# A transformer layer on one core: warm-up operand, causal masks, weight splits, twelve transposes of squares and two normalised tiles change their engine or place

**Profiler page.** How to read it: one execution, slowest core, us unless ns; L and a number is a source line. 1 busy time by engine, 2 the same in 40 slices (tenths; PEclk the granted TensorE clock), 3 DMA queues, 4 the chain that set the end, 5 groups by cost and what they waited for, 6 DMA issues and landing times.

```text
span 649.7 us, 10204 instructions
## 1 busy us (share of the span) xinstructions
PE 634.4 (98%) x3228; PEld 530.3 (82%) x3228; DVE 511.0 (79%) x986; ACT 429.2 (66%) x526; POOL 91.9 (14%) x118
## 2 busy tenths in 40 slices
PE   8999999999999999999999999999999999999994
PEld 5887888888888888888888667888888888888883
DVE  3558999989999899998999986666666666666675
ACT  6599999899888998989977464333333333333333
POOL 1224212222222212222021310000000000000001
PEclk9999999999999999999999999999999999999998
DMA  7032121101211021110020100111111111111101
GB/s 258 1 98 66 66 66 35 33 6 62 66 34 33 2 66 34 34 34 1 34 84 1 33 10 25 55 48 48 42 47 46 43 48 48 48 48 48 48 26 65
DMA packets 25606, 30.72 MB, mean 47 GB/s; under 512 B 7392, under 2 KB 21856, under 8 KB 25568
## 3 DMA queue, kind: packets, MB, share of 16 engines
q1 hardware_dynamic: 25008, 29.86, 15.2%
q10 hardware_dynamic: 560, 0.39, 0.2%
HBM read 29.13 MB, written 1.12 MB: 47 GB/s over the span
## 4 chain that ended last, share of the span: by engine, by line
PE 89%; DVE 5%; ACT 2%; issue 2%; POOL 1%; DVEq 0%; ACTq 0%; POOLq 0%
PE psum_attn L1399 64%; PE psum_attn L1670 20%; PE psum_attn L1445 4%; DVE res L1056 1%; DVE prob_sum L1009 1%; DVE prob_lo L923 1%; DVE stats L1226 1%; POOL rstd L585 1%; PE psum_attn L1395 1%; ACT capped L678 0%; ACT v_all L811 0%; ACT k_norm L811 0%; DVE key_sum L1036 0%; ACT prob L700 0%; PE psum_attn L1463 0%
## 5 line engine op out<-in xcount | busy, mean ns | idle before, releaser
L858 ACT ACTIVATE capped<-psum_attn,b 128x1024 f32<-128x1024 f32 x44 | 49.1, 1117 | 147.2 <-PE psum_attn L1399 147.2
L1264 DVE TENSOR_TENSOR qT_lo<-prob,qT_hi 128x1024 fp32r<-128x1024 f32 x43 | 52.7, 1226 | 75.7 <-ACT qT_hi L867 75.7
L1399 PE MATMUL psum_attn<-x_hi,wq_hi 128*128 128x512 f32 x244 | 96.0, 393 | 0.3 <-ACT capped L847 0.3
L1399 PE MATMUL psum_attn<-x_hi,wq_lo 128*128 128x512 f32 x244 | 95.4, 391 | 0.0
L1399 PE MATMUL psum_attn<-x_lo,wq_hi 128*128 128x512 f32 x244 | 95.4, 391 | 0.0
L700 ACT ACTIVATE prob<-capped 128x1024 f32<-128x1024 f32 (+1 forms) x80 | 77.8, 972 | 10.0 <-DVE prob_sum L1009 2.8
L678 ACT ACTIVATE capped<-psum_attn 128x1024 f32<-128x1024 f32 (+1 forms) x80 | 75.1, 939 | 7.9 <-PE psum_attn L1399 7.1
L1670 PE MATMUL psum_attn<-qT_hi,wq_hi 128*128 128x512 f32 x184 | 72.9, 396 | 0.6 <-DVE qT_lo L923 0.6
L1670 PE MATMUL psum_attn<-qT_lo,wq_hi 128*128 128x512 f32 x184 | 72.7, 395 | 0.0
L1670 PE MATMUL psum_attn<-qT_hi,wq_lo 128*128 128x512 f32 x184 | 72.5, 394 | 0.0
L923 DVE TENSOR_TENSOR prob_lo<-prob,prob_hi 128x1024 fp32r<-128x1024 f32 (+1 forms) x59 | 67.8, 1149 | 4.3 <-ACT prob_hi L710 4.2
(11 more groups left out here) (170 smaller groups left out, 1374.6 us busy)
## 6 DMA issues: line engine op xcount, KB each, us to landing
wq_raw<-in_w SPq DMA_DIRECT2D x92, 128.0 KB, 2.0
rinv_all<-rinv SPq DMA_DIRECT2D x16, 512.0 KB, 4.0
wq_raw<-in_wq SPq DMA_DIRECT2D x4, 512.0 KB, 5.0
wo_raw<-in_wo SPq DMA_DIRECT2D x4, 512.0 KB, 4.4
prob_sum<-in_xT SPq DMA_DIRECT2D x2, 512.0 KB, 4.5
res<-in_x SPq DMA_DIRECT2D x1, 1024.0 KB, 10.0
oT_lo<-rinv SPq DMA_DIRECT2D x2, 512.0 KB, 3.8
capped<-in_wkv SPq DMA_DIRECT2D x1, 512.0 KB, 6.6
```

What stands on the lines that cost most here:

```text
L858: nc.scalar.activation(hidden[:, s, :], slot[s], ACT.Relu, bias=bias).then_inc(relu_done.sem, 1)
L1264: nc.vector.tensor_tensor(h_lo[:, s, :], gated[:, s, :], f32(h_hi[:, s, :]), ALU.subtract).then_inc(h_split.sem, 1)
L1399: mm = nc.tensor.matmul(out, stationary, moving, start=first and j == 0, stop=final and j == len(passes) - 1, skip_group_check=True)
```

**Timings so far.**

| | before |
|---|---|
| median of three runs | 650.81 us |
| profiled execution | 651.51 us, span 649.7 us |
| PE busy | 634.4 us (98%) |
| DVE busy | 511.0 us (79%) |
| ACT busy | 429.2 us (66%) |
| POOL busy | 91.9 us (14%) |

**Computes.**

```python
# x: (1, 1024, 256); 16 query heads of 128, 4 key/value heads
q, k = rmsnorm(x @ wq.T, q_gamma), rmsnorm(x @ wk.T, k_gamma)      # per head of 128
v = x @ wv.T
attn = 50.0 * tanh(q @ k.T * 128 ** -0.5 / 50.0)
attn = softmax(where(causal, -inf, attn))
x = layernorm(x + (attn @ v) @ wo.T)
shared = mean over 2 experts of relu(x @ sw1 + sb1) @ sw2 + sb2    # hidden 176
gates  = top 6 of 32 of softmax(x @ router_w + router_b), scaled to sum 1
routed = sum over 32 experts of gate * (relu(x @ rw1 + rb1) @ rw2 + rb2)
out = layernorm(x + shared + routed)
```

**Modification.**

- The seven warm-up matmuls on the identity (made by POOL) become nine on a block of zeros that DVE's first instruction writes.
- The causal masks of head 15, which DVE added from a table, are made by POOL as in all other heads; the table and its making go.
- The splits of the first expert weights (`mixed`, `w1`, `w2`; `hi` on ACT, `lo` on POOL) are issued earlier: from head 15's steps 0 to 2 to head 14's steps 3 and 4 and head 15's step 0.
- In the first layernorm DVE normalises tiles 2 and 3 (of 8) in place of ACT; the second is shared out as before.
- In heads 2 to 13, the first block's squares of head h+2 are transposed in step 1 behind the transposes of the sums of probabilities, not ahead of the step's weighing; DVE sums them in step 2 behind `sum_keys`, not in step 1.

```diff
-NORM_ACT = (6, 6)
+NORM_ACT = ((0, 1, 4, 5), (0, 1, 2, 3, 4, 5))
+NORM_DVE = tuple(tuple(i for i in range(NT) if i not in tiles) for tiles in NORM_ACT)
...
         @block.gpsimd
-            nc.gpsimd.memset(causal[:], 0.0).then_inc(consts.sem, 1)
...
-            nc.gpsimd.affine_select(out=causal[:], in_=causal[:], compare_op=ALU.is_ge, fill=MASKED, base=0,
-                                    pattern=[[0, 2], [1, P]], channel_multiplier=-1).then_inc(mask_made.sem, 1)
...
-            for n in range(STEPS - NSTEP):
+            for n in range(STEPS):
                 h, i = divmod(n, NSTEP)
-                if n + 2 < STEPS - NSTEP and masks_of(n + 2):
+                if n + 2 < STEPS and masks_of(n + 2):
                     mask(n + 2)
+                if h == H - 2 and i == 3:
+                    mixed_lo_part()
+                if h == H - 2 and i == 4:
+                    for step in range(NWHOLE):
+                        w1_lo_part(step)
+                if h == H - 1 and i == 0:
+                    for step in range(NWHOLE):
+                        w2_lo_part(step)
...
         @block.scalar
-                if h == H - 1 and i == 0:
+                if h == H - 2 and i == 3:
                     mixed_hi_part()
-                if h == H - 1 and i == 1:
+                if h == H - 2 and i == 4:
                     for step in range(NWHOLE):
                         w1_hi_part(step)
-                if h == H - 1 and i == 2:
+                if h == H - 1 and i == 0:
                     for step in range(NWHOLE):
                         w2_hi_part(step)
...
         @block.vector
+            nc.vector.memset(q_square[:, 0:P], 0.0).then_inc(zeroed.sem, 1)
...
-                    if h + 2 < H:
+                    if h < 2:
                         square_sum(nth(h + 2), 0, early_ps)
...
                     if h >= 1:
                         sum_keys(h - 1, 1)
+                    if 2 <= h < H - 2:
+                        square_sum(nth(h + 2), 0, early_ps)
                     add(n, 0)
...
-                    if h == H - 2:
-                        dve.wait_ge(mask_made.sem, mask_made.at(0))
-                        mask(n + 2)
...
             add(n)
-            mask(n + 3)
             residual(H - 2, 0, 0)
             add(n + 1)
-            mask(n + 4)
             residual(H - 2, 0, 1)
...
             statistics(0, 0)
             add(STEPS - 3)
             residual(H - 2, 1, 0)
+            normalise(0, 0, x1)
             add(STEPS - 2)
...
         @block.tensor
-            pe.wait_ge(consts.sem, consts.at(3))
-            for _ in range(7):
-                nc.tensor.matmul(psum[:, 7, 0:P], ident[:], ident[:], start=True, stop=True)
+            pe.wait_ge(zeroed.sem, zeroed.at(0))
+            for _ in range(9):
+                nc.tensor.matmul(psum[:, 7, 0:P], q_square[:, 0:P], q_square[:, 0:P], start=True, stop=True)
+            pe.wait_ge(consts.sem, consts.at(2))
...
-                if i == 1 and h + 2 < H:
+                if i == 1 and h < 2:
                     pe.wait_ge(q_copied.sem, q_copied.at(NB * nth(h + 2)))
                     turn_squares(nth(h + 2), 0, early_ps)
...
                     turn_sums(h - 1, 1, late_ps)
+                if i == 1 and 2 <= h < H - 2:
+                    pe.wait_ge(q_copied.sem, q_copied.at(NB * nth(h + 2)))
+                    turn_squares(nth(h + 2), 0, early_ps)
```

More of the change, by code:

```diff
@@ L219, in layer @@
         gammas = sb("gammas", [P, 2])
-        causal = sb("causal", [P, 2, P])
         q_square = sb("q_square", [P, T])
@@ L310, in layer @@
         wq_in, wo_in = signal("wq_in", unit=16), signal("wo_in", unit=16)
-        consts, mask_made = signal("consts"), signal("mask_made")
+        consts, zeroed = signal("consts"), signal("zeroed")
         q_projected, q_squared, q_copied = signal("q_projected"), signal("q_squared"), signal("q_copied")
@@ L334, in layer @@
                                                  signal("weighted"))
-        masked, last_masked = signal("masked"), signal("last_masked")
+        masked = signal("masked")
         added = signal("added")
@@ L519, in _ @@
             sp.dma_start(out[:, 0:HALF, :], result[:, 0:HALF, :]).then_inc(stored.sem, 16)
-            sp.wait_ge(normed[1][1].sem, normed[1][1].value(0, NT - NORM_ACT[1] - 1))
-            sp.dma_start(out[:, NORM_ACT[1]:, :], result[:, NORM_ACT[1]:, :]).then_inc(stored.sem, 16)
+            sp.wait_ge(normed[1][1].sem, normed[1][1].value(0, len(NORM_DVE[1]) - 1))
+            sp.dma_start(out[:, NORM_DVE[1][0]:, :], result[:, NORM_DVE[1][0]:, :]).then_inc(stored.sem, 16)
             sp.wait_ge(stored.sem, stored.value(0, 2))
@@ L528, in _ @@
             nc.gpsimd.memset(ident[:], 0.0).then_inc(consts.sem, 1)
-            nc.gpsimd.memset(causal[:], 0.0).then_inc(consts.sem, 1)
-            pool.wait_ge(consts.sem, consts.at(2))
+            pool.wait_ge(consts.sem, consts.at(1))
             nc.gpsimd.affine_select(out=ident[:], in_=ident[:], compare_op=ALU.not_equal, fill=1.0, base=0,
                                     pattern=[[-1, P]], channel_multiplier=1).then_inc(consts.sem, 1)
-            nc.gpsimd.affine_select(out=causal[:], in_=causal[:], compare_op=ALU.is_ge, fill=MASKED, base=0,
-                                    pattern=[[0, 2], [1, P]], channel_multiplier=-1).then_inc(mask_made.sem, 1)
             def inverse_root(t):
@@ L553, in mask, with mixed_lo_part, w1_lo_part, w2_lo_part @@
                 last.then_inc(masked.sem, 1)
+            def mixed_lo_part():
+                pool.wait_ge(mixed_hi_done.sem, mixed_hi_done.at(0))
+                nc.gpsimd.tensor_tensor(mixed_lo, mixed_raw, f32(mixed_hi), ALU.subtract).then_inc(mixed_split.sem, 1)
+            def w1_lo_part(step):
+                pool.wait_ge(w1_hi_done.sem, w1_hi_done.value(0, step))
+                nc.gpsimd.tensor_tensor(w1_lo[:, step], w1_raw[:, step], f32(w1_hi[:, step]),
+                                        ALU.subtract).then_inc(w1_split.sem, 1)
+            def w2_lo_part(step):
+                pool.wait_ge(w2_hi_done.sem, w2_hi_done.value(0, step))
+                nc.gpsimd.tensor_tensor(w2_lo[:, step], w2_raw[:, step], f32(w2_hi[:, step]),
+                                        ALU.subtract).then_inc(w2_split.sem, 1)
             for t in range(len(FRONT) - 1):
@@ L683, in exp @@
                 act.wait_ge(tanh_done.sem, tanh_done.at(n))
-                if masks_of(n) and n < STEPS - NSTEP:
+                if masks_of(n):
                     act.wait_ge(masked.sem, masked.at(mask_event(n)))
-                elif masks_of(n):
-                    act.wait_ge(last_masked.sem, last_masked.at(mask_event(n) - mask_event(STEPS - NSTEP)))
                 if n < 2:
@@ L807, in normalise @@
             def normalise(k, b, to):
-                tiles = range(b * HALF, min((b + 1) * HALF, NORM_ACT[k]))
+                tiles = [i for i in NORM_ACT[k] if i // HALF == b]
                 act.wait_ge(norm_shift_done.sem, norm_shift_done.value(k, b))
@@ L914, in _ @@
                 normalise(1, b, result)
-            act.wait_ge(normed[1][0].sem, normed[1][0].value(0, NORM_ACT[1] - 1))
-            tiles = slice(HALF, NORM_ACT[1])
+            act.wait_ge(normed[1][0].sem, normed[1][0].value(0, len(NORM_ACT[1]) - 1))
+            tiles = slice(HALF, NORM_DVE[1][0])
             act.dma_start(dram["out"].rearrange("(i p) d -> p i d", p=P)[:, tiles, :],
@@ L983, in wo_lo_part @@
                 lo(wo_lo[:], wo_raw[:], wo_hi[:]).then_inc(wo_split.sem, 1)
[L985 to L991, removed]
             def prob_lo_part(n):
@@ L1234, in statistics, with normalise @@
                                         ALU.mult).then_inc(norm_minus.sem, 1)
-            def normalise(k, to):
-                dve.wait_ge(norm_rstd.sem, norm_rstd.value(k, 1))
-                for i in range(NORM_ACT[k], NT):
+            def normalise(k, b, to):
+                dve.wait_ge(norm_rstd.sem, norm_rstd.value(k, b))
+                for i in NORM_DVE[k]:
+                    if i // HALF != b:
+                        continue
                     nc.vector.tensor_scalar(to[:, i, :], norm_in[k][:, i, :], mean_var[:, k, i, 0:1],
@@ L1342, in _ @@
             whole_lo(0, 0)
-            normalise(0, x1)
+            normalise(0, 1, x1)
             whole_lo(1, 0)
@@ L1387, in _ @@
                 statistics(1, b)
-            normalise(1, result)
+            normalise(1, 1, result)
         @block.tensor
         def _(pe):
-            pe.wait_ge(consts.sem, consts.at(3))
-            for _ in range(7):
-                nc.tensor.matmul(psum[:, 7, 0:P], ident[:], ident[:], start=True, stop=True)
+            pe.wait_ge(zeroed.sem, zeroed.at(0))
+            for _ in range(9):
+                nc.tensor.matmul(psum[:, 7, 0:P], q_square[:, 0:P], q_square[:, 0:P], start=True, stop=True)
+            pe.wait_ge(consts.sem, consts.at(2))
```

(6 more changed lines are left out.)

**Forecast.** TensorE was taken to bound the kernel, busy 634.4 of 649.7 us. Gains of 0.3 (start), 0.4 and 0.5 us (last heads) summed to 1.2 us, giving 649.6 us, range 648.2 to 651.3.

**Outcome.** The kernel needs nearly the same time, 0.21% more.

The changed kernel takes 652.43 us (median of 11 runs, 652.01 to 653.07); the kernel before, on the same chips, 650.88 us (11 runs, 650.55 to 651.81). The ratio is 1.0021, 95% interval 1.0014 to 1.0029: slower by about 0.2%, outside the range of the forecast.

A forecast was written before the change was run, and what follows sets the result against it.

The forecast's parts named there:

- Their number stays, so I count nothing.: Twelve heads: four transposes move behind four others, their number unchanged, so no gain or loss was counted.
- Both then end near 323.2. That is close, but in time.: Heads: key sum moves up 0.68 us, so it and the sum of squares end before the second transposes at 323.36.
- The strongest way to the other side: Slower case, 653.3 us: late sums of squares, 0.15 us in twelve heads; 1 us in head 14; less 0.3 us at start.
- 1 us for GpSimd's subtractions: Head 14, within the slower case: GpSimd's subtractions stretch VectorE's work, costing 1 us.
- The last heads, 0.4 + 0.5 us.: Gains: 0.4 us from GpSimd's earlier splits and masks shortening VectorE's queue, 0.5 us from VectorE normalising two tiles.
- The start, 0.3 us.: Warm-up: matmuls begin about 0.8 us earlier on VectorE's cleared operand, shrinking half-speed work by 0.4 us; 0.3 us counted.
- The half speed that the forecast took from the first eight passes: Start: eight passes took 4.96 us, the next eight 3.60, so about 1.4 us were put down to the slower start.

**Why the prediction was wrong.**

Forecast were 649.6 us (648.2 to 651.3) and a gain; measured were 652.43 us and a loss. The main cause of the outcome is the new place of the transposes of squares in heads 2 to 13: these heads take 248.92 us in place of 246.52, +2.40 us. With all transposes put back and the rest of the change kept, the heads took 246.57 us and the kernel 649.84; with the moved transposes alone on the kernel before, 248.98 us and 653.54, against 651.02.

- **"Their number stays, so I count nothing."** This step failed first. The count of TensorE's instructions was right, but the order mattered. Four transposes, 0.36 us, had stood between the scores and the weighing, and in heads 3, 7 and 11 they covered the wait for `prob_lo`, the rest part of the probabilities, which DVE delivers late there because it has just split the next values. In head 7 of the kernel before it was ready 0.14 us ahead of the weighing (196.50 and 196.64), less than the 0.36 us that moved. Without the cover the weighing starts 0.28 us later than the scores allow (0.45 in place of 0.17 us after the last pass). With that split moved to a later step and the transposes left in their new place, all three lags went and the heads saved 0.88 us. The forecast checked the waits that the moved work itself has, not those of the work that moves up into its place.
- **"Both then end near 323.2. That is close, but in time."** This step failed too. It was read in head 13, the mildest of three like heads. In head 13 of the kernel before the key sum began 0.81 us ahead of the second transposes (322.55 and 323.36), in head 5 only 0.21 us (158.70 and 158.91). DVE is later there. In head 4 it also splits keys, 0.69 us, which it has not to do in head 12; that fits, but no run tested it. So the sum of squares, now behind the key sum, came 0.44 us late in head 5, 0.42 in head 9 and 0.15 in head 13. Even in head 13, the one that was read, the transposes so waited, though it was forecast that they would not. With the transposes put back in these three heads alone they took 20.55, 20.55 and 20.58 us in place of 21.08, 21.09 and 20.70.
- **The strongest way to the other side** (late sums in the heads where DVE splits weights, 653.3 us) named the right neighbourhood and a time near the measured one, but at 0.15 us in all twelve heads and without the gain of the last heads. Its 1 us for GpSimd's subtractions did not come: through head 14 the distance between the two traces grew by 0.05 us (2.03 to 2.08). It had the second wait and not the first, so that its time came near is in part luck.
- **The last heads, 0.4 + 0.5 us.** The sum held: from head 13 on the kernel is 0.81 us shorter with the change and 0.86 with the transposes put back. Its two terms were mis-sized. The wait of 0.85 us for the residual, of which 0.4 were counted, went almost whole: TensorE is 0.72 us nearer to the kernel before at that place. From the start of DVE's add to the residual behind it there were 1.47 us, and now 0.73; 0.21 of the gain is the mask that DVE no longer adds in between. DVE's two normalised tiles let TensorE end its transposes 0.79 us earlier still, but lengthen DVE's queue, and 1.04 us are lost until the next product, which waits 0.54 us for `x_lo`; 0.4 us come back where TensorE had waited for DVE anyway. That leaves about 0.1 us of this term in place of 0.5, and 0.7 of the other in place of 0.4: that their sum held is luck. That the early subtractions run beside DVE was right, and harmless: the add of 128 columns took 0.72 us, not 1.34. The Trainium skill, "SBUF — State Buffer", section "SBUF: two separate sides", says that DVE and GpSimd share one pair of ports as an exclusive lock. The traces agree: the add ended 0.15 us behind the subtraction beside it in both kernels (356.88 behind 356.73, and 358.34 behind 358.19), and took 1.34 and 0.72 us against 0.28 where GpSimd is quiet.
- **The start, 0.3 us.** Not settled, but near in three of four comparisons. Taken from the measured times, the start's share is what heads 2 to 13 and the part behind them leave over. For the changed kernel, 1.55 us slower, less 2.40, plus 0.81, it is nothing. For the three other kernels with the new start it is a gain of 0.37 us (all transposes put back), 0.25 (put back in heads 5, 9 and 13) and 0.29 (value split later); for the one with the old start, nothing. The intervals of these times reach 0.5 to 0.9 us to either side, so this is a hint and no proof. A single profile cannot decide it, since the start differs from run to run: with the old warm-up the transposes behind the first sixteen passes began at 13.27 and 12.56 us, with the new one at 12.87, 12.56, 11.94 and 12.36. The half speed that the forecast took from the first eight passes does not show in the granted clock either, which read 1.00 (2.4 GHz) from 2 to 10 us in both kernels.

The lags in the changed kernel add up to about 2.0 us (0.96 more in front of the weighing, 1.06 more in front of the second transposes, over heads 2 to 13). Two more parts make up most of the difference to 2.40. The first is the restart: where the weighing had to wait for `prob_lo`, its first pass took 0.33 or 0.34 us to the next one's start, and 0.23 or 0.24 in heads 4, 8, 12 and 13, where it had not. That is 0.1 us in each of seven heads, also in 5 and 9, where the wait itself was 0.03 us or less. The second goes the other way: heads 6 and 10 of the kernel before are 0.17 and 0.18 us longer than their neighbours, which fits a wait for a residual of DVE: it ends at 169.90 us, and the projection that needs its PSUM bank begins at 169.96. In the changed kernel TensorE comes later and that delay is gone; it is back when the transposes of heads 5 and 9 are put back. So the forecast's reading that TensorE's matmuls in the heads follow each other without a gap was not quite right: the waits there are too short to be printed.

The Trainium skill, "PSUM — Partial Sum Buffer", section "Engine vs sequencer instructions", says that matmuls start and complete in program order. The traces agree: in heads 3, 7 and 11 the wait of 0.28 us went into the total in full, with the restart (0.34 to 0.39 us a head), since nothing behind it passed it. The Trainium skill, "Perfetto Trace Analysis", section "Identifying the Most-Contended Engine", says that the busy share of matmuls is no good measure of how near TensorE is to its limit. Here it is 98% in the kernel before and in the changed one, though these heads became 2.4 us longer.

**What to carry to other kernels.**

On an engine that is busy throughout, an instruction that waits for nothing may be covering another's wait. Before moving it, ask of the work that takes its place how long its operand had been ready, and ask it in every kind of head, not in one: here the slack between the key sum and the transposes was 0.81 us in head 13 and 0.21 in head 5. Where passes are drawn overlapping, compare starts and not idle times: two traces laid side by side by one recurring instruction showed at once which heads had grown.

**What the runs showed of the hardware.**

- A wait of 0.28 us on TensorE can show as no idle time at all in the profile, and one of 0.44 us as 0.28, since the passes before it are drawn longer than the distance to their successors.
- A first pass of 512 columns took about 0.34 us to the next one's start when it had waited for DVE, and 0.24 when it had not.
- Joining two groups of four transposes saved nothing to speak of: the heads in which nobody waited (4, 8, 12) took 20.50 to 20.51 us with them joined and 20.51 to 20.52 apart.
- The eight passes behind the warm-up took 4.20, 4.23, 3.62 and 4.02 us in four runs with the new warm-up, and 4.96 and 4.07 in two with the old one. One trace says little on the start.
